# A graph network's sort preparation and first edge stage, with work moved between engines and reordered

**Profiler page.** The page is one execution under the profiler, slowest core; times in us unless marked ns, Lnnn a source line. Parts: engine busy times, 40 slices in busy tenths (PEclk is TensorE's granted clock), DMA queues, the critical chain, the costliest instruction groups (busy, mean ns, idle before and its releaser), DMA issues. The chain is left out here.

```text
span 5292.7 us, 101099 instructions
## 1 busy us (share of the span) xinstructions
PE 4100.6 (77%) x23535; PEld 2723.7 (51%) x23536; DVE 4081.2 (77%) x9357; ACT 3114.1 (59%) x12311; POOL 3894.9 (74%) x3918
## 2 busy tenths in 40 slices
PE   1444444444999999999999877787877779999998
PEld 1333333333888888888888642232323234445444
DVE  6676676665888888888888557777777669999998
ACT  3111111113777777777777566666666558888887
POOL 2677777776887777777777247777777758888887
PEclk9677777776999999999999569999999989999998
DMA  8433343332333333333335123333333450000000
GB/s 300 140 114 113 116 122 114 113 116 84 102 100 95 99 100 93 100 97 95 99 99 70 38 93 104 109 105 109 104 109 105 118 47 5 5 4 4 4 4 4
DMA packets 272658, 470.30 MB, mean 89 GB/s; under 512 B 94695, under 2 KB 177754, under 8 KB 272298
## 3 DMA queue, kind: packets, MB, share of 16 engines
q0 software_dynamic: 115840, 243.64, 17.4%
q1 hardware_dynamic: 144454, 187.72, 12.1%
q10 hardware_dynamic: 12004, 34.83, 1.6%
HBM read 373.68 MB, written 92.28 MB: 88 GB/s over the span
## 5 line engine op out<-in xcount | busy, mean ns | idle before, releaser
L1086 POOL DMA_INDIRECT e_u<-u_table,e_rec x928 | 952.4, 1026 | 352.2 <-issue 271.1
L1757 PE MATMUL m_p_q<-m_q,m_onehot 128*128 128x512 f32 x1856 | 909.9, 639 | 305.8 <-DVE mix_sum L1802 252.0
L1695 POOL DMA_INDIRECT m_q<-x_table,m_rec x928 | 898.3, 968 | 298.6 <-issue 267.7
L727 POOL DMA_INDIRECT records<-b_stage,b_islot x832 | 847.3, 1018 | 317.9 <-issue 249.5
L1757 PEld LDWEIGHTS m_p_q<-m_q,m_onehot 128*128 128x128 f32 x1856 | 357.7, 202 | 857.2 <-issue 710.0
L2062 ACT ACTIVATE f_prod<-f_p_u,f_agg 128x64 f32<-128x64 f32 x3136 | 691.0, 430 | 131.5 <-PE f_p_u L1975 122.9
L1802 DVE TENSOR_TENSOR mix_sum<-mix_sum,m_p_q 128x512 f32 x928 | 636.2, 686 | 132.1 <-DVE mix_sum L1802 42.5
L750 ACT COPY b_stage<-b_features 128x256 f32<-128x256 f32 x208 | 84.3, 405 | 953.1 <-DMA records<-b_stage,b_islot 905.3
L1711 ACT ACTIVATE m_q<-m_q,m_rec 128x160 f32<-128x160 f32 x928 | 320.9, 416 | 396.3 <-DMA m_q<-x_table,m_rec 396.1
L1225 ACT ACTIVATE e_h_t<-e_p_turn,gb 128x512 f32<-128x512 f32 x464 | 335.3, 773 | 356.6 <-PE e_p_turn L1132 355.9
L1149 PE MATMUL e_p_v<-w,e_h_t 128*128 x3712 | 498.5, 290 | 0.0
(11 more groups left out here) (305 smaller groups left out, 9764.9 us busy)
## 6 DMA issues: line engine op xcount, KB each, us to landing
b_line_b<-edge_lines SPq DMA_DIRECT2D x52, 1024.0 KB
records<-b_pad_rec ACTq DMA_DIRECT2D x1, 33408.0 KB, 101.9
e_rec<-records SPq DMA_DIRECT2D x58, 576.0 KB
m_rec<-records SPq DMA_DIRECT2D x58, 576.0 KB
b_features<-in_edge_attr_dram SPq DMA_DIRECT2D x207, 128.0 KB
e_u<-u_table,e_rec POOLq DMA_INDIRECT x928
m_q<-x_table,m_rec POOLq DMA_INDIRECT x928
records<-b_stage,b_islot POOLq DMA_INDIRECT x832, 2.2
```

The costliest lines, as they stand in the source:

```text
L727: nc.gpsimd.indirect_dma_start(dram["rec"], bass.IndirectOffsetOnAxis(ap=islot[0:rows, r, j:j + 1], axis=0), stage[0:rows, r, j, :], None) ...
L1086: nc.gpsimd.indirect_dma_start(u[:, r, j, :], None, dram["u"], bass.IndirectOffsetOnAxis(ap=index[:, q, j, R_COL:R_COL + 1], axis=0)).then ...
L1695: nc.gpsimd.indirect_dma_start(q[:, r, j, 0:QROW], None, dram["x1"], bass.IndirectOffsetOnAxis(ap=index[:, g, j, R_COL:R_COL + 1], axis=0))\
L1757: nc.tensor.matmul(p_q[s.slot(SUMS) * T + j][:, :], onehot[:, s.slot(SUMS), j, :], q[:, r, j, Q_X:QEND], start=True, stop=True).then_inc(s ...
```

**Timings so far.**

| what | value |
|---|---|
| median of 3 runs | 5292.72 us (5280.61 to 5308.46) |
| the profiled execution | 5294.4 us, span 5292.7 us |
| busy over the span | PE 77%, VectorE 77%, ScalarE 59%, GpSimd 74% |
| 0 to 130 us (preparation) | PE 23.30, VectorE 91.99, ScalarE 42.62, GpSimd 35.66 us busy; DMA share 0.83 |
| 1050 to 1320 us (the sort ends, edges begin) | PE 126.83, VectorE 162.32, ScalarE 63.01, GpSimd 190.20 us busy |
| 1720 to 2780 us (first edge stage) | PE 1026.14, VectorE 888.86, ScalarE 799.91, GpSimd 814.28 us busy; PE clock 0.98 |

**Reference program.**

```python
logits = leaky_relu(concatenate([xn[col], xn[row]]) @ w_att + b_att)   # xn: the first 128 of 160 features
flow_in = concatenate([xn[col], edge_attr])                            # 128 + 64 features
def direction(mask, w1, b1, g1, be1, w2, b2, g2, be2):                 # row < col, and row > col
    attn = masked_softmax(logits, mask[:, None])                       # over all edges
    h = relu(ln(attn * flow_in @ w1 + b1) * g1 + be1)                  # 256
    h = relu(ln(h @ w2 + b2) * g2 + be2)                               # 128
    return segment_sum(where(mask, h, 0), row)
...
msgs = ...      # second layer: per edge, from x of the neighbour and 4 edge features
agg = segment_sum(msgs, row)
return layernorm(x + node_update(x, agg))
```

**Modification.** In the preparation the two lists of edge ends are loaded by two queues; the pads are stored before the mix weights are scaled; the zeroing and laying out of the mix weights move from ScalarE's queue to SyncE's; and the dot products of every node with the attention weights, which GpSimd multiplied and ScalarE summed, are done by transposes and products on TensorE, with ScalarE copying. In the edge stage GpSimd's half of the one-hot compare joins VectorE's, the last ReLU moves from VectorE to ScalarE, the direction is read into a register by `load_row`, a wait of the second product is dropped and one of the node sum moved to the end of its list, and the order and the lags of the parts are new on TensorE, ScalarE and VectorE.

```diff
+            def load_ends(eng, i):
+                name, full, most = ("src", "dst")[i], (CHUNKS - 1) * CHUNK, HALF // 16 * 16
+                whole = t[name][0:HALF * CHUNK].rearrange("(q e) -> q e", q=HALF)
+                rest_of = t[name][HALF * CHUNK:full].rearrange("(q e) -> q e", q=HALF - 1)
+                eng.dma_start(src_i[i][0:most, 0, :], whole[0:most]).then_inc(loaded, 16)
+                eng.dma_start(src_i[i][0:most, 1, :], rest_of[0:most]).then_inc(loaded, 16)
+                eng.dma_start(src_i[i][most:HALF, 0, :], whole[most:HALF]).then_inc(loaded, 16)
+                eng.dma_start(src_i[i][most:HALF - 1, 1, :], rest_of[most:HALF - 1]).then_inc(loaded, 16)
+                eng.dma_start(src_i[i][HALF - 1:HALF, 1, 0:LAST], t[name][full:E].unsqueeze(0)).then_inc(loaded, 16)
+
             with nc.Block() as block:
                 @block.sync
                 def _(sp):
-                    sp.wait_ge(filled, 2)
-                    full = (CHUNKS - 1) * CHUNK
-                    for i, name in enumerate(("src", "dst")):
-                        whole = t[name][0:HALF * CHUNK].rearrange("(q e) -> q e", q=HALF)
-                        sp.dma_start(src_i[i][:, 0, :], whole).then_inc(loaded, 16)
-                        rest_of = t[name][HALF * CHUNK:full].rearrange("(q e) -> q e", q=HALF - 1)
-                        sp.dma_start(src_i[i][0:HALF - 1, 1, :], rest_of).then_inc(loaded, 16)
-                        sp.dma_start(src_i[i][HALF - 1:HALF, 1, 0:LAST], t[name][full:E].unsqueeze(0)).then_inc(loaded, 16)
+                    sp.wait_ge(filled, 1)
+                    load_ends(sp, 0)
+                    sp.dma_start(w["watt"][:, :], t["L0_gnn_w_att"].rearrange("(c k) o -> k (c o)", c=2)).then_inc(watt_in, 16)
                     sp.wait_ge(cleared, 1)
-                    sp.dma_start(att[:, :, :].rearrange("p c k -> p (c k)"),
-                                 t["L0_gnn_w_att"].rearrange("k o -> (k o)").partition_broadcast(P)).then_inc(x_in, 16)
                     sp.dma_start(x_s[:, 0:NBLK - 1, :], t["x"][0:(NBLK - 1) * P, :].rearrange("(b p) f -> p b f", p=P))\
                         .then_inc(x_in, 16)
                     sp.dma_start(x_s[0:NLAST, NBLK - 1, :], t["x"][(NBLK - 1) * P:N, :]).then_inc(x_in, 16)
-                    for dst, src in weights:
-                        sp.dma_start(dst, src).then_inc(w_in, 16)
                     sp.wait_ge(line_ready, 1)
                     for i in range(2):
                         sp.dma_start(dram["lines"][i].rearrange("(h q e) -> q h e", h=2, q=HALF), line[:, i, :, :])\
                             .then_inc(line_out, 16)
+                    sp.wait_ge(w_zeroed, 1)
+                    zero_mix_weights(kit, sp, zeros, w_laid)
+                    laid = lay_mix_weights(kit, sp, raw, raw2, eye, w_scaled, w_laid)
                     sp.wait_ge(line_out, 32)
+                    sp.wait_ge(w_laid, laid)
 
                 @block.gpsimd
                 def _(pool):
...
@@ -400,33 +406,28 @@
                            allow_small_or_imprecise_dtypes=True).then_inc(made, 1)
                     G.iota(tile_f[:, :], [[P, SLOTS]], base=0, channel_multiplier=0,
                            allow_small_or_imprecise_dtypes=True).then_inc(made, 1)
-                    pool.wait_ge(x_in, 48)
-                    for k in range(2 * NBLK // SOME):
-                        i, b = k % 2, k // 2 * SOME
-                        if k >= 2:
-                            pool.wait_ge(ab_ready, k - 1)
-                        G.tensor_tensor(prod[:, i, :, :], x_s[:, b:b + SOME, 0:D],
-                                        att[:, i, :].unsqueeze(1).to_broadcast([P, SOME, D]), ALU.mult).then_inc(weighed, 1)
 
                 @block.scalar
                 def _(act):
+                    act.wait_ge(filled, 2)
+                    load_ends(act, 1)
                     act.wait_ge(constants, 4)
-                    scale_mix_weights(kit, act, raw, raw2, eye, w_loaded, w_scaled, w_zeroed, w_laid, zeros)
-                    act.wait_ge(cleared, 4)
-                    act.wait_ge(loaded, 16 * 6)
-                    laid = lay_mix_weights(kit, act, raw, raw2, eye, w_scaled, w_laid)
-                    act.wait_ge(x_in, 48)
+                    load_mix_weights(kit, act, raw, raw2, w_loaded)
+                    for dst, src in weights:
+                        act.dma_start(dst, src).then_inc(w_in, 16)
+                    act.wait_ge(cleared, 3)
                     pads = pad_rec[:, :, :].rearrange("p r w -> p (r w)").unsqueeze(1)
-                    act.dma_start(dram["rec"].rearrange("(p q r) w -> p q (r w)", p=P, r=16)[:, 0:SLOTS // 16, :],
-                                  pads.to_broadcast([P, SLOTS // 16, 16 * RW])).then_inc(records_clear, 16)
-                    for k in range(2 * NBLK // SOME):
-                        i, b = k % 2, k // 2 * SOME
-                        act.wait_ge(weighed, k + 1)
-                        for more in range(SOME):
-                            last = nc.scalar.activation(prod[:, i, more, :], prod[:, i, more, :], ACT.Identity,
-                                                        bias=zero_s[:, 0:1], accum_out=ab_s[:, b + more, i:i + 1])
-                        last.then_inc(ab_ready, 1)
-                    act.wait_ge(w_laid, laid)
+                    act.dma_start(dram["rec"].rearrange("(p q r) w -> p q (r w)", p=P, r=PADS)[:, 0:SLOTS // PADS, :],
+                                   pads.to_broadcast([P, SLOTS // PADS, PADS * RW])).then_inc(records_clear, 16)
+                    scale_mix_weights(kit, act, raw, raw2, eye, w_loaded, w_scaled)
+                    for k in range(FOURS):
+                        some = min(4, NBLK - 4 * k) * P
+                        act.wait_ge(four_turned, k + 1)
+                        if k >= 2:
+                            act.wait_ge(dotted, k - 1)
+                        nc.scalar.copy(xt4[:, k % 2, 0:some], p_t[k % 2][:, 0:some]).then_inc(four_ready, 1)
+                    act.wait_ge(dotted, FOURS)
+                    nc.scalar.copy(ab_s[:, :, :].rearrange("p b i -> p (b i)"), p_ab[:, 0:2 * NBLK]).then_inc(ab_ready, 1)
 
                 @block.tensor
                 def _(pe):
...
@@ -454,6 +455,21 @@
                     nc.tensor.matmul(held.rearrange("p (j b) -> p j b", j=PER), ident[:, :],
                                      starts[:, :].unsqueeze(1).to_broadcast([P, PER, BINS]), start=True, stop=False,
                                      skip_group_check=True).then_inc(held_ready, 1)
+                    pe.wait_ge(watt_in, 16)
+                    pe.wait_ge(x_in, 32)
+                    for k in range(FOURS + 1):
+                        if k < FOURS:
+                            if k >= 2:
+                                pe.wait_ge(four_ready, k - 1)
+                            for b in range(4 * k, min(4 * k + 4, NBLK)):
+                                last = nc.tensor.transpose(p_t[k % 2][:, b % 4 * P:(b % 4 + 1) * P], x_s[:, b, 0:D], ident[:, :])
+                            last.then_inc(four_turned, 1)
+                        if k >= 1:
+                            pe.wait_ge(four_ready, k)
+                            for b in range(4 * k - 4, min(4 * k, NBLK)):
+                                last = nc.tensor.matmul(p_ab[:, 2 * b:2 * b + 2], xt4[:, (k - 1) % 2, b % 4 * P:(b % 4 + 1) * P],
+                                                        w["watt"][:, :], start=True, stop=True)
+                            last.then_inc(dotted, 1)
                     pe.wait_ge(held_ready, 1)
 
                 @block.vector
...
@@ -1050,7 +1076,7 @@
 
         def direction(eng, s):
 
-            return eng.value_load(dir_s[0:1, bass.ds(s.n(), 1)], min_val=0, max_val=1)
+            return load_row(eng, dir_s[0:1, bass.ds(s.n(), 1)], 1, 1)[0]
 
         @block.sync
         def _(sp):
...
@@ -1087,16 +1112,7 @@
                         u[:, r, j, :], None, dram["u"],
                         bass.IndirectOffsetOnAxis(ap=index[:, q, j, R_COL:R_COL + 1], axis=0)).then_inc(u_in[r], 16)
 
-            def compare(s):
-
-                if s.trip is not None or s.at >= RING:
-                    engine.wait_ge(summed, s.n(1, 1 - RING))
-                for j in range(2):
-                    last = nc.gpsimd.tensor_scalar(onehot[:, s.slot(RING), j, :], iota_f[:, :],
-                                                   rec[:, s.slot(WINDOW), j, R_LOC0:R_LOC0 + 1], None, ALU.is_equal)
-                last.then_inc(onehot_ready, 1)
-
-            pipeline(pool, STEPS, WINDOW, [(0, gather), (8, compare)])
+            pipeline(pool, STEPS, WINDOW, [(0, gather)])
 
         @block.tensor
         def _(pe):
...
@@ -1139,7 +1155,6 @@
                 engine.wait_ge(ht_ready, s.n(1, 1))
                 if s.trip is not None or s.at >= 2:
                     engine.wait_ge(scaled2, s.n(1, -1))
-                    engine.wait_ge(sq2_done, s.n(T, -T))
```

(74 more changed lines are left out.)

4 lines of the change are left out of this document (1 added, 3 removed).

**Forecast.** TensorE and GpSimd were each taken to hold the first edge stage's step near 6.8 us. Gains of 81 us there, 12 in the preparation and a few from fill and drain, about 95, gave 5200 us, between 5110 and 5275.

**Effect.** The kernel now needs 1.4% less time.

| what | before | after |
|---|---|---|
| median of 5 runs each | 5289.81 us (5280.61 to 5308.46) | 5223.55 us (5176.75 to 5250.5) |
| the profiled execution | 5292.7 us span | 5248.8 us span |
| mean granted clock of TensorE | 0.892 | 0.868 |

The ratio is 0.986, with a 95% interval of 0.9817 to 0.9903. The profiled execution of after is the slowest of its five.

What follows compares the result with a forecast made beforehand.

Steps and rivals of the forecast that it cites:

- What the prediction had at zero: Stages outside the first edge stage and preparation: the prediction gave no term for any change in their time.
- 81 us for the edge stage: First edge stage: 0.35 us less per step over 232 steps, 81 us.
- 12 for the preparation: Preparation: clearing of the records issued at about 34 us instead of 46.24, so scatter can begin 12 us earlier.
- the pipeline's fill and drain: Pipeline: shorter fill and drain may give a few more us.
- The two terms: The sized gains: 81 us in the first edge stage and 12 us in the preparation.
- The edge step: First edge stage, 232 steps of four tiles: the step was to go from 6.85 to 6.5 us.
- one pause of TensorE: First edge stage, ahead of the transposes: a wait for normalised rows in the same turn, 0.35 us a step to win.
- a gap at a read of the direction: TensorE, first edge stage: pauses at the two products that read a direction first, about 0.1 us each.
- The stalls at the loop's end: Loop's end: the change was said to leave these stalls as they are.
- TensorE and GpSimd were each forecast to hold the step near 6.8 us alone: First edge stage: both engines full, GpSimd at 6.7 us a step; either alone would hold it near 6.8.
- The rival, a step of 7.2 us in a fixed order of ScalarE and VectorE: Edge stage: ScalarE, given 0.55 us more, and VectorE wait in turn; kernel ends at 5365 us; slower had chance 0.08.

**Why the kernel got 66 us faster, and where another 67 went.**

**The main cause.** The kernel got faster because its preparation became 21 us and its first edge stage 119 us shorter. It got only 66 us faster because the diff also moved ScalarE's loop of the last node stage to another place in its instruction stream. In the new place each turn of that loop fetches its instructions anew: 2.4 to 2.7 us from the branch to the next instruction, and not 0.2, and TensorE's clock often falls for long behind it. That stage, whose code is unchanged, took 1056.4 us in place of 962.3 in the profiled executions. It is shown by moving the loop alone. With 88 instructions that do nothing ahead of it, which by the fetches in the traces puts it where the kernel before has it, the changed kernel had turns of 0.2 us, a last stage of 962.6 us and a time of 5156.55 us, ratio 0.9757. With 40 ahead of it the kernel before had turns of 2.4 to 2.7 us, a last stage of 1024.6 us and a time of 5341.16 us, ratio 1.0092.

**The loop's place.** The loop has 356 instructions, and they come in packets of 8192 bytes. The fetches within a turn lie some 130 instructions apart, and a move by 128 changed the turns of neither kernel, so a packet is taken as a block of 128. The runs agree with this reading: the loop stays loaded where it lies in three blocks and is fetched again, by five packets a turn, where it reaches into a fourth. That no other limit gives the same pattern was not tried. The Trainium skill, page Runtime: NRT & Kernel Launch, section Instruction fetch mechanics, states that a taken branch whose target is not in the window of two pages held forces a DMA fetch of the target before execution goes on. The traces agree with the forced fetch (2.4 us, five packets a turn). They differ on the block: the page has 16 KiB and 256 instructions, the packets here are 8192 bytes. With two pages of 256 a move by 128 would have changed the slow turns of the changed kernel, and it did not.

**What the prediction had at zero.** Its sum was 81 us for the edge stage, 12 for the preparation and a few for the pipeline's fill and drain, about 95, and it took every stage that the diff doesn't touch as it was. That step failed: in the profiled executions the last stage gave back 94.1 us and the second edge stage 6.7. In the second edge stage it is VectorE's loop, of 278 instructions, whose turn went from 0.3 to about 3 us, with 12 packets of instructions in the stage before and 69 after. All six kernels with the new order show it (a stage of 1214.5 to 1218.6 us), none of the other five does (1208.7 to 1211.9); moving this loop alone was not tried. The two terms that the sum did have came out too small, 93 us for a measured 139, and the loss that had no term was larger than what they missed. So the forecast of 5200 us for a measured 5223.55 came close by luck: with its loop in the old place the kernel took 5156.55.

**The edge step: 6.5 us forecast, 6.23 measured.** The forecast put the win at one pause of TensorE, 0.35 us ahead of the transposes, which waited for the normalised rows. Between VectorE's first passes over `e_v`, 1500 to 2500 us, the median step was 6.78 us before and 6.23 after, 0.55 less. The pause went as forecast: the median time from the node sum's weight loads to the loads behind them was 1.23 us before and 0.89 after. What was missed is a gap at a read of the direction. The forecast named such gaps, at about 0.1 us each, and left them out of its sum; the one ahead of the first product, 0.20 us, went, as that product now follows the node sum directly. The gaps of 0.17 and 0.23 us at the second product stayed. The term was 81 us and measured 118.6. What made the pause go is not the new order alone: with only the compares and the ReLU moved, and TensorE in its old order, TensorE's wait for these rows was already down to 1.0 us in 1400 to 2700, from 24.6.

**The stalls at the loop's end were forecast to stay as they are.** They did not quite. In the same 1000 us the steps took 41 us over their median before and 60 after, so the turns cost more, and the stage won less than 0.55 x 232 = 128 us.

**TensorE and GpSimd were each forecast to hold the step near 6.8 us alone.** Neither did; the step of 6.78 took both. With the compares and the ReLU moved but the old order kept, the median step was 6.58 us. With the new order but half of the compare back on GpSimd, which had been put at 6.7 us a step, it was 6.53; with both parts 6.23. Over the whole stage the moved work alone seems to win nothing: the stage took 1661.2 us with it, 1631.3 with the new order and GpSimd as full as before, 1545.0 with both, against 1663.6. But the moved work in the old order lost its 0.20 us a step again in long steps around the loop's turns, 76 us over the median in 1000 us where the kernel before had 41. Why they grew stays open.

**The preparation: 12 us forecast, 20.8 measured.** The clearing of the records, 100.5 us long, was what the first scatter waited for, as forecast. It was issued at 26.35 us (46.24 in the kernel before) and not at the 34 put down: ScalarE's loads ahead of it, which begin at 2.05 us, were over sooner than estimated.

**The rival, a step of 7.2 us in a fixed order of ScalarE and VectorE,** did not come about. ScalarE had 0.63 us more a step (0.55 was put down), and its wait for the transposes of the normalised rows, 284.1 us in 1400 to 2700 before, was 1.6 in 1400 to 2600 after.

**The clock.** In the kernel before, TensorE's granted clock fell to 0.50 for about 3.4 us at a time in this stage and came back to 1.00, apart from the stage's first 13 and last 35 us. In the profiled execution of the changed kernel it stayed at 0.50 for 31 to 34 us behind seven of the nine turns, from 1 to 5 us after the branch on, and in these stretches TensorE was busy almost throughout and the other engines a little over half the time. It comes with the long turn: with the loop moved by 88 no such stretch was seen between the first turn and the kernel's last 20 us. The long turn doesn't suffice, though, and neither does the place decide. With 110 ahead of the loop the turns were as long, the clock fell for some 3.4 us at a time, and the stage took 988.4 us. With 128 ahead, which leaves the place in the block as it was, only two of the nine turns had a long fall, and the stage took 1009.6 us. Why the clock comes back at once behind one turn and not behind another stays open. The spread of the changed kernel fits it, 5177 to 5250 us at mean clocks of 0.889 to 0.868, against 5154 to 5159 with the loop in its old place; only one execution of each was profiled. The Trainium skill, page TensorE: Matmul & The Clock Gate, section HAM oscillation — how this bites in real kernels, describes a kernel in which a wait in every tile throws TensorE back to half its clock and the loss is paid again after each. The trace agrees in part: TensorE had paused 1.56 us for ScalarE at the turn where the clock went from 1.00 to 0.52. But it then stayed at 0.50 for some 30 us in which TensorE did not pause.

**What to carry to other kernels.**

A change to an early stage moves the code of all later ones. After any edit, compare the stages that were not edited as well, and look at the turn of each loop (from the branch to the next instruction) and at the packets of the instruction queue: 219 before and 315 after told of it in one line. A loop close to what an engine holds, 356 instructions for four steps here, can be fast or slow by its place alone; instructions that do nothing ahead of it are a cheap test, and a shorter loop might be the lasting cure (not tried). And when two engines are nearly equally full, price the change of both together, and look at the loop's turns beside the usual step: the stage won 2 us by the moved work in the old order, 32 by the new order with GpSimd as full as before, 119 by the two, though the median step fell by 0.20, 0.25 and 0.55 us.

**What the runs showed of the hardware.**

- The place of a loop of 356 instructions decided 2.4 or 0.2 us a turn: moves by 0 and 128 were good and one by 40 bad in the kernel before; by 88 good, by 0, 110 and 128 bad in the changed one.
- Forty instructions that do nothing, ahead of a loop, made the kernel before 47 us slower (5293.72 to 5341.16 us); 88 made the changed kernel 67 us faster.
- Turns of 2.4 us or more in place of 0.2, nine of them, cost 26 us in an execution in which the clock came back after 3.4 us each time, and 94 us in one in which it stayed at half for 31 to 34 us behind seven of them.
